# The feed-forward of a hybrid transformer layer: third and fourth layers of two chunks in the two halves of TensorE's array, with another order of the chunks

**Profiler page.** How to read it: one execution, slowest core, us unless ns; L and a number is a source line. 1 busy time by engine, 2 the same in 40 slices (tenths; PEclk the granted TensorE clock), 3 DMA queues, 4 the chain that set the end, 5 groups by cost and what they waited for, 6 DMA issues and landing times. The chain is left out here.

```text
span 8145.2 us, 163210 instructions
## 1 busy us (share of the span) xinstructions
PE 7508.5 (92%) x64448; PEld 2698.0 (33%) x64448; DVE 6885.6 (85%) x8962; ACT 6208.0 (76%) x11230; POOL 3537.0 (43%) x4675
## 2 busy tenths in 40 slices
PE   6899988999889998899988999889998899989999
PEld 4322343223432234322343223432234322343223
DVE  5799768997689976899768997689976999669996
ACT  3599755997569975699756997569975699656996
POOL 4256233652336623355233662345513456134661
PEclk9899988999899998999998999999999999999999
DMA  0121101221012200121001210022200222002210
GB/s 31 48 47 44 29 12 49 47 47 24 12 54 44 47 23 12 55 47 44 21 12 56 47 44 22 9 58 46 48 21 7 62 43 48 23 4 63 45 44 25
DMA packets 591392, 297.66 MB, mean 37 GB/s; under 512 B 477238, under 2 KB 515638, under 8 KB 590582
## 3 DMA queue, kind: packets, MB, share of 16 engines
q1 hardware_dynamic: 590588, 286.82, 14.5%
HBM read 123.83 MB, written 67.37 MB: 23 GB/s over the span
## 5 line engine op out<-in xcount | busy, mean ns | idle before, releaser
L1459 DVE TENSOR_REDUCE mall<-ps 128x1 f32<-128x1024 f32 x4096 | 4662.3, 1212 | 80.7 <-PE ps L1396 80.0
L1544 ACT ACTIVATE work<-ps 128x512 f32<-128x512 f32 x8192 | 4335.7, 598 | 177.9 <-PE ps L1411 33.6
L1425 PE MATMUL ps<-work,vbuf 128*32 128x256 f32 x32768 | 2620.7, 392 | 58.6 <-ACT hh L1550 58.6
L1396 PE MATMUL ps<-kop,qop 48*128 48x512 bf16 x8192 | 2521.0, 386 | 46.8 <-DVE mall L1459 25.9
L1411 PE MATMUL ps<-qop,kop 51*128 51x512 bf16 x8192 | 2511.7, 384 | 24.6 <-DMA qop<-mT 13.7
L1425 PEld LDWEIGHTS ps<-work,vbuf 128*32 128x32 f32 x32768 | 654.0, 108 | 1727.8 <-issue 1001.7
L1411 PEld LDWEIGHTS ps<-qop,kop 51*128 51x128 bf16 x8192 | 512.9, 93 | 1783.4 <-ACT work L1544 1657.5
L1484 POOL TENSOR_TENSOR mall<-mall 128x16 f32<-128x16 f32 x512 | 113.9, 222 | 1772.8 <-DVE mall L1459 1752.8
L251 POOL TENSOR_TENSOR rstd<-rstd,nhalf 128x8 f32<-128x8 f32 x64 | 109.3, 1708 | 1637.8 <-DVE rstd L245 1637.8
L443 POOL TENSOR_TENSOR hh<-work,hmask 128x1024 f32<-128x1024 f32 x256 | 521.2, 2064 | 452.2 <-POOLq L1648 331.1
L1510 POOL TENSOR_TENSOR work<-work,none 128x16 f32<-128x16 f32 x224 | 650.6, 2904 | 18.2
(11 more groups left out here) (179 smaller groups left out, 8666.0 us busy)
## 6 DMA issues: line engine op xcount, KB each, us to landing
qop<-scratch SPq DMA_DIRECT2D x512, 64.0 KB
scratch<-work SPq DMA_DIRECT2D x32, 768.0 KB, 4.2
scratch<-hh SPq DMA_DIRECT2D x32, 768.0 KB, 3.6
kop<-scratch SPq DMA_DIRECT2D x256, 96.0 KB
vbuf<-in_x SPq DMA_DIRECT2D x9, 2048.0 KB, 8.3
qop<-scratch SPq DMA_DIRECT2D x512, 32.0 KB
kop<-scratch SPq DMA_DIRECT2D x256, 64.0 KB
out<-x SPq DMA_DIRECT2D x64, 256.0 KB, 2.1
```

Source lines behind the costliest of these rows:

```text
L1396: pe.matmul(ps[:, b + n, :], qop[r:r + KQ, s, i, t * P:(t + 1) * P], kop[r:r + KQ, s, i, half(n)], start=True, stop=True).then_inc(s_ms, 1)
L1425: mm = pe.matmul(ps[VW * i:VW * (i + 1), OB, cols], vp[:, b, t, (G * gl + i) // 2, :], prob[:, u % PS, i, cols], start=t == 0 and part == ...
L1459: v.tensor_reduce(mall[:, m // CUT % 2, to, col:col + 1], ps[:, b:b + NB, :].rearrange("p b n -> p (b n)"), AX.X, ALU.max).then_inc(s_mr, 1)
L1544: act.activation(prob[:, u % PS, hl, :], ps[:, EB[slot % len(EB)], :], ACT.Exp, scale=scale).then_inc(s_ex, 1)
```

**Starting point.**

| | us |
|---|---|
| median of 3 runs | 8156.35 (8153.01 to 8161.66) |
| the profiled execution | 8150.33 |
| its span | 8145.2 |
| TensorE busy | 7508.5 (92%) |
| VectorE busy | 6885.6 (85%) |
| ScalarE busy | 6208.0 (76%) |
| GpSimd busy | 3537.0 (43%) |
| mean granted TensorE clock | 0.959 |

**Computes.**

```python
x = x + attention_a(layernorm(x))
x = x + ffn(layernorm(x))
x = x + attention_b(layernorm(x))
x = x + ffn(layernorm(x))              # x is 16 x 1024 x 256, float32

def ffn(x):
    gf = global_net(x.mean(axis=1, keepdims=True))
    out = x
    for _ in range(3):
        h = gelu(out @ w1 + b1)        # 256 -> 256
        h = gelu(h @ w2 + b2)          # 256 -> 128
        h = gelu(h @ w3 + b3)          # 128 -> 64
        tf = sigmoid(h @ w4 + b4)      # 64 -> 1
        coupling = 0.1 + adaptive_range * (0.7 * gf + 0.3 * tf - 0.5) * 2.0
        out = out + coupling * twist(out)
    return out                         # twist permutes the four quarters of a row, with signs
```

**Modification.** The third layer of a group's two chunks writes the two halves of the partitions of one PSUM bank (64 output features each), so that one GELU of 128 partitions serves both; the fourth layer reads its two chunks from the two halves of the rows. `w4` and `b3` are stored twice for it, in partitions 0 to 63 and 64 to 127. The order of (cycle, chunk) is another on every engine: after cycle 0 of both groups come cycle 1 of A, cycle 1 of Z, cycle 2 of A and cycle 2 of Z, with parts of one group between those of the other. `turned` runs on GpSimd; in `f2` the statistics of the next input come earlier on VectorE.

```diff
-            a3 = [qf[0:64, half(n)] for n in range(CH)]
+            a3 = [qf[:, half(CH + p)] for p in range(CH // NB)]
...
-            ORDER = [(i, n) for i, group in ((0, A), (1, A), (0, Z), (2, A), (1, Z), (2, Z)) for n in group]
-            COUPLED = [(i, n) for i, n in ORDER if i < CYCLES - 1]
-            OPENED = [(0, 0), (0, 1), (0, 2), (1, 0), (1, 1), (0, 3), (2, 0), (2, 1), (1, 2), (1, 3), (2, 2), (2, 3)]
-
-            def nth(order, i, n):
-
-                return order.index((i, n)) + 1
+            COUPLED = CH * (CYCLES - 1)
+
+            def nth(i, n):
+
+                return CH * i + n + 1
+
+            def nth_pair(i, group):
+
+                return CH // NB * i + group[0] // NB + 1
...
-                    def layer1(n):
+                    def layer1(n, ks=(0, 1)):
                         b, cols = chunk_of(n)
-                        for k, w in enumerate((w1, w1t)):
+                        for k in ks:
+                            w = (w1, w1t)[k]
...
-                    def layer3(i, n):
-                        pe.wait_ge(s_a2, nth(ORDER, i, n))
-                        pe.matmul(ps[0:64, 2 * n + 1, :], w3[:, :], a2[n], start=True, stop=True).then_inc(s_l3, 1)
-
-                    def layer4(i, n):
-                        pe.wait_ge(s_a3, nth(ORDER, i, n))
+                    def layer3(i, group):
+                        for j, n in enumerate(group):
+                            pe.wait_ge(s_a2, nth(i, n))
+                            mm = pe.matmul(ps[64 * j:64 * (j + 1), 2 * group[0] + 1, :], w3[:, :], a2[n],
+                                           start=True, stop=True)
+                        mm.then_inc(s_l3, 1)
+
+                    def layer4(i, group):
+                        pe.wait_ge(s_a3, nth_pair(i, group))
+                        both_of = a3[group[0] // NB]
                         if i < CYCLES - 1:
-                            pe.matmul(ps[:, 2 * n, :], w4r[:, :], a3[n], start=True, stop=True).then_inc(s_l4, 1)
+                            for j, n in enumerate(group):
+                                r = slice(64 * j, 64 * (j + 1))
+                                pe.matmul(ps[:, 2 * n, :], w4r[r, :], both_of[r, :], start=True,
+                                          stop=True).then_inc(s_l4, 1)
                         else:
                             for t in range(4):
-                                mm = pe.matmul(ps[:, 2 * n + 1, t:t + 1], a3[n][:, t * P:(t + 1) * P], w4[:, :],
-                                               start=True, stop=True)
-                            mm.then_inc(s_col, 1)
-
-                    def layers(i, group):
-                        for layer in (layer2, layer3, layer4):
-                            for n in group:
-                                layer(i, n)
+                                for j, n in enumerate(group):
+                                    r = slice(64 * j, 64 * (j + 1))
+                                    mm = pe.matmul(ps[:, 2 * n + 1, t:t + 1], both_of[r, t * P:(t + 1) * P], w4[r, :],
+                                                   start=True, stop=True)
+                                    if t == 3:
+                                        mm.then_inc(s_col, 1)
 
                     layer1(0)
                     layer1(1)
-                    layers(0, A)
-                    layer1(2)
-                    layers(1, A)
+                    layer2(0, 0)
+                    layer2(0, 1)
+                    layer1(2, (0,))
+                    layer3(0, A)
+                    layer1(2, (1,))
+                    layer4(0, A)
                     layer1(3)
-                    layers(0, Z)
-                    layers(2, A)
-                    layers(1, Z)
+                    layer2(0, 2)
+                    layer2(0, 3)
+                    layer2(1, 0)
+                    layer3(0, Z)
+                    layer2(1, 1)
+                    layer4(0, Z)
+                    layer3(1, A)
+                    layer4(1, A)
+                    layer2(1, 2)
+                    layer2(1, 3)
+                    layer3(1, Z)
+                    layer4(1, Z)
+                    layer2(2, 0)
+                    layer2(2, 1)
+                    layer3(2, A)
+                    layer4(2, A)
...
-                    layers(2, Z)
+                    layer2(2, 2)
+                    layer2(2, 3)
+                    layer3(2, Z)
+                    layer4(2, Z)
...
-                    def inner(i, group):
-                        for n in group:
-                            act.wait_ge(s_l2, nth(ORDER, i, n))
-                            act.activation(a2[n], ps[:, 2 * n, :], ACT.Gelu, bias=b2[:, 0:1]).then_inc(s_a2, 1)
-                        for n in group:
-                            act.wait_ge(s_l3, nth(ORDER, i, n))
-                            act.activation(a3[n], ps[0:64, 2 * n + 1, :], ACT.Gelu, bias=b3[:, 0:1]).then_inc(s_a3, 1)
+                    def gelu2(i, n):
+                        act.wait_ge(s_l2, nth(i, n))
+                        act.activation(a2[n], ps[:, 2 * n, :], ACT.Gelu, bias=b2[:, 0:1]).then_inc(s_a2, 1)
+
+                    def gelu3(i, group):
+                        act.wait_ge(s_l3, nth_pair(i, group))
+                        act.activation(a3[group[0] // NB], ps[:, 2 * group[0] + 1, :], ACT.Gelu,
+                                       bias=b3[:, 0:1]).then_inc(s_a3, 1)
 
...
-                    inner(0, A)
+                    gelu2(0, 0)
+                    gelu2(0, 1)
+                    layer1(2)
+                    gelu3(0, A)
                     coupling(0, A)
-                    layer1(2)
+                    layer1(3)
                     again(0, A)
-                    inner(1, A)
+                    gelu2(0, 2)
+                    gelu2(0, 3)
+                    gelu2(1, 0)
+                    gelu3(0, Z)
+                    gelu2(1, 1)
+                    coupling(0, Z)
+                    gelu3(1, A)
+                    again(0, Z)
+                    gelu2(1, 2)
+                    gelu2(1, 3)
                     coupling(1, A)
-                    layer1(3)
+                    gelu3(1, Z)
+                    coupling(1, Z)
                     again(1, A)
-                    inner(0, Z)
-                    coupling(0, Z)
-                    inner(2, A)
+                    gelu2(2, 0)
+                    gelu2(2, 1)
+                    gelu3(2, A)
                     last(A)
-                    again(0, Z)
                     if following:
                         act.wait_ge(s_nb2, 2)
-                        act.wait_ge(s_pre, nth(COUPLED, 1, 1))
+                        act.wait_ge(s_pre, nth(1, 1))
                         for t in range(T):
                             act.activation(nh[:, t, :], xin[:, t, :], ACT.Identity, bias=nb[:, t:t + 1],
                                            scale=rstd[:, t:t + 1]).then_inc(s_nh, 1)
-                    inner(1, Z)
-                    coupling(1, Z)
                     again(1, Z)
                     if following:
                         for n in range(NB):
                             act.wait_ge(s_ntp, 4 * (n + 1))
                             for c in range(C):
                                 act.copy(hT[:, 0, c, half(n)], ps[:, c * NB + n, :]).then_inc(s_nl, 1)
-                    inner(2, Z)
+                    gelu2(2, 2)
+                    gelu2(2, 3)
+                    gelu3(2, Z)
                     last(Z)
...
-                    couple(0, 0)
-                    couple(0, 1)
-                    keep(2)
-                    turned(0)
-                    turned(1)
-                    couple(1, 0)
-                    couple(1, 1)
-                    keep(3)
                     if q is not None:
                         v.wait_ge(s_in, 16)
                         for b in range(PB):
                             for t in range(T * b, T * (b + 1)):
                                 v.bn_stats(st[:, t, :], xin[:, t, :]).then_inc(norm[0], 1)
                             spread(v, norm, b)
-                    couple(0, 2)
-                    couple(0, 3)
-                    turned(2)
-                    turned(3)
+                    keep(2)
+                    couple(0, 0)
+                    couple(0, 1)
+                    keep(3)
+                    for i, n in ((0, 2), (0, 3), (1, 0), (1, 1), (1, 2), (1, 3)):
+                        couple(i, n)
                     factors(0)
-                    at = (T - 1, T) if q is None else (3, 4)
-                    for t in range(T + 1):
-                        if t in at:
-                            couple(1, 2 + at.index(t))
-                        if t < T:
-                            add_twisted(0, t)
+                    for t in range(T):
+                        add_twisted(0, t)
                     if q is None:
...
                 def _(pool):
```

(66 more changed lines are left out.)

**Outcome.** The edit cost 1.5% of the run time.

| | us |
|---|---|
| kernel before, median of 4 runs beside it | 8154.76 (8153.01 to 8161.66) |
| changed kernel, median of 4 runs | 8267.2 (8258.49 to 8280.79) |
| ratio | 1.0146, 95% interval 1.0128 to 1.0164 |
| profiled execution of the changed kernel, its span | 8267.4 |

A forecast was written before the change was run, and what follows sets the result against it. TensorE was taken to set the feed-forward's pace until about 1259, then waits. First feed-forward +6 us and second +3, times eight, gave about 70 us more: 8225 us, range 8140 to 8300.

The forecast's parts named there:

- The tail: After the earlier pair's last tanh: factors, eight blocks, statistics, aggregate, root, shift, 15.8 us, ending 2 us after the next stage's old start.
- When the tanh comes: Earlier pair's last tanh in the feed-forward: 73 us after the first matmul at full clock, near 1272 against 1259.35.
- the lower clock: TensorE matmuls from 46 us on would run partly at the lower clock, estimated 4 us more on the path.
- Its premise: TensorE would be under half busy from 46 us on in the feed-forward.
- The turning: VectorE drops eight operations of 1.22 us, none of them last in its stage; no price named for GpSimd.
- the forecast of 70 us: Whole kernel slower by about 70 us: first feed-forward +6 us, second +3, times eight.
- The two feed-forwards: First feed-forward +6 us; second +3, its normalisation of the next pair hanging likewise, its statistics moved into idle time.
- What was to end no later: Later pair ends near 1281 instead of 1285.6; VectorE's own tail, an unbroken run of 26 us, ends where it did.
- The halves: Third layer's 1.93 us becomes about 1, fourth likewise, six times each: some 10 us of TensorE saved per feed-forward.

**Why the prediction was right in direction and low in size.**

The main cause of the slowdown is the new order of the chunks. It makes the first sequence's last tanh late (78.5 us after the first matmul instead of 60.7), and on that tanh hangs a tail of sums and statistics that the next stage's input waits for. Put in without the halves and without GpSimd, the new order alone made the kernel 1.0116 times as long (8242.9 us against 8151.9). With the halves added the ratio was 1.0080, 65 us. With the first sequence's third cycle moved back ahead of the second sequence's second cycle as well, it was 1.0039: the place of the third cycle is 33 of these 65 us, and the rest of the order holds the other half. The second cause is that the turning (the two VectorE operations per chunk that prepare V for the second cycle) moved to GpSimd: it makes the difference between 1.0080 and the changed kernel's 1.0146, and put alone into the old order it gives 1.0097.

- **The tail.** The prediction said that the factors, eight blocks, statistics, aggregate, root and shift, 15.8 us in all, would follow the first sequence's last tanh without slack and start the next stage late. The changed kernel shows 15.5 us without a gap, and means over eight rounds put the start of the next stage's input 15.5 to 15.6 us behind that tanh in three kernels with the late third cycle (94.1 - 78.5, 92.5 - 76.9, 93.8 - 78.3). In the kernel before, the end of this tail had 2.8 us of slack; the second sequence's tanh set the start. This step held.
- **When the tanh comes.** Forecast 73 us after the first matmul at the full clock, and with 4 us for the lower clock 77; measured 78.5 in the changed kernel and 76.9 with the turning on VectorE. The sum was nearly right for the kernel without GpSimd's part. The lower clock cost about what was said: ahead of this tanh, second-layer groups took 5.40 and 6.41 us for 3.60 each with the turning on VectorE, 4.6 us more, and 2.84 for 1.88 and 5.09 for 3.60 in the changed kernel, 2.5 us more. Its premise was off: TensorE was to be under half busy from 46 us on, and was busy 61% of the time (28.3 of the 46.4 us from 47 us after the first matmul to the next stage's input).
- **The turning.** The step that failed: the prediction took eight operations of 1.22 us off VectorE and put no price on GpSimd doing them. In the changed kernel GpSimd's operations stand in VectorE's way: two couplings' additions take 3.27 and 3.25 us for 1.22 and one multiplication 2.43 us. With the turning back on VectorE the kernel took 8216.7 us, 50 us less. With these 50 us the forecast of 70 us would have come to about 120, beside the 112 measured; the forecast without them, 70 us, is close to the 65 us of that experiment. The range reached up to 8300 us and so holds 8267.2, but no term of the sum stood for the part that GpSimd has in it: that is the width of the range and not the mechanism.
- **The two feed-forwards.** The prediction put the feed-forward ahead of the second attention 6 us later and the one that ends the round 3 us. Measured to the start of the next stage's input 7.7 us for the first, and to the next stage's table load 5.3 us for the second, 13.0 us together and 104 us over eight rounds. With the turning on VectorE they are 6.1 and 3.4 us, which is what was forecast.
- **What was to end no later.** The second sequence was to end near 82 us after the first matmul at the full clock, earlier than before the change, and VectorE's statistics where they did. In the block read the second sequence's last tanh came at 90.2 us (88.0 with the turning on VectorE) instead of 86.9, and VectorE ended its statistics at 104.0 us instead of 99.2. Both steps missed; neither set the start of the next stage's input, for which ScalarE waited 3.50 us longer, until GpSimd's `nb`.
- **The halves.** The prediction counted some 10 us of TensorE time saved per feed-forward and no gain in the result. In the block read, six third and six fourth layers take 16.4 us for 23.4: 7 us and not 10, since three third layers still take 1.92 us and one fourth layer 1.88 us. Put alone into the old order the halves made the kernel 1.0031 times as long: the pair's second third layer waits for its GELU and TensorE then waits 0.78 us for the common GELU, so a stretch of 3.77 us stays at 3.75 us. In the new order they do help, 26 us: 1.0116 becomes 1.0080.

What stays open: the stretch from the next stage's input to ScalarE's table load for the second attention takes 85.1 us on average in the changed kernel, 82.8 in the kernel before, 83.4 with the turning on VectorE, and 86.4 with the turning on GpSimd in the old order. Part of it is the next stage's first sixteen matmul records, which took 9.3, 8.1, 9.0 and 9.8 us on average in these four (7.13 to 10.21 us in single rounds); in three blocks where they took 7.13, 8.63 and 10.16 us the granted clock was 1.00, 0.82 and 0.70. Whether GpSimd has a part in that was not shown. The lower clock was never taken away by itself, so its share of the order's loss is read from durations, not from an experiment. The earlier place of the next input's statistics on VectorE, in the feed-forward that ends the round, was in every run with the new order and never taken back alone. The parts do not add up either: order with halves (1.0080) and GpSimd's part alone (1.0097) would give 1.0177, and together they gave 1.0146.

**What to carry to other kernels.**

When two independent chains share the engines, ask what hangs behind the end of each, and not only how full the engines are: here the first chain had a tail of 15.6 us that cost nothing while the second chain covered it (with 2.8 us to spare), and an order that gives the first chain no lead exposed it. Two matmuls in two halves of the array are worth their saving only if the operands of both are ready and other matmuls fill the wait for the common result. Work moved to GpSimd is not free for VectorE: look at what VectorE has to do in the same microseconds, small operations too.

**What the runs showed of the hardware that was not expected.**

- VectorE and GpSimd took turns on whole instructions. A VectorE addition with two inputs in SBUF, 1.22 us alone, took 3.27 us beside a GpSimd multiplication, and GpSimd's, 2.35 us beside an idle VectorE, took 3.27 us. The Trainium skill, SBUF — State Buffer, section "SBUF: two separate sides", calls this a lock that the instruction which starts first holds to its end, for VectorE operations with two SBUF inputs beside a GpSimd operation that reads SBUF; the traces agree with it.
- Small operations waited as long: three operations on 128 x 8 elements of 0.16 to 0.29 us took 2.20 to 2.32 us, each ending right after a GpSimd operation of 2.3 us or more. Reads of PSUM by VectorE were not held up: two copies of 128 x 512 took 1.28 us together beside GpSimd's subtraction.
- Two matmuls in the two column halves (128 x 64) and in the two row halves (64 x 128) ran together where the operands of both were ready: 1.08 and 1.13 us for four records that took 1.93 and 1.98 us. The Trainium skill, TensorEngine Tiling (Array Packing), section "Key Properties", says that tiles work independently and can run matmuls in parallel. By that rule two halves take about the time of one, as here.
- Time won ahead of TensorE was in part lost again to its clock. With the turning back on VectorE, ScalarE ended the second cycle's couplings 2.2 us earlier than in the changed kernel (65.4 for 67.6 us after the first matmul, 1273.95 - 1208.57 and 1280.85 - 1213.24), and the first sequence's tanh came only 0.9 us earlier: eight matmul records between them took 6.41 us instead of 5.09 us. The granted clock from 47.3 us after the first matmul to that tanh was 0.77 instead of 0.83.
